# Zero products in six more gaps of TensorE in the first and last experts' phases of an eight-core transformer kernel

## The chip, the cores and the metric

The kernel runs on all 8 cores of one Trainium2 chip. Each core takes one sequence of the batch and works alone; nothing is exchanged between cores. The metric is the device time of one execution in microseconds (us), set by the slowest core. The times shown are the median of several runs, and one further execution was recorded with the hardware profiler.

## The reference

The input is `[8, 512, 128]`, float32. Four layers follow each other, each an attention block and a feed-forward block with a residual sum and a layer norm after each block. Cut to what matters here:

```python
x = _layernorm(x + _L0_attn_ref(...)); x = _layernorm(x + _L0_ffn_ref(...))   # experts, hidden 352
x = _layernorm(x + _L1_attn_ref(...)); x = _layernorm(x + _L1_ffn_ref(...))   # dense
x = _layernorm(x + _L2_attn_ref(...)); x = _layernorm(x + _L2_ffn_ref(...))   # experts, hidden 64
x = _layernorm(x + _L3_attn_ref(...)); x = _layernorm(x + _L3_ffn_ref(...))   # experts, hidden 512

# _L0_ffn_ref: every expert e of 8, coefficient zero where a token did not choose it
h = jax.nn.silu(xe @ w1[e]) * (xe @ w3[e])
out = out + h @ w2[e] * m
# _L3_ffn_ref
h = new_gelu(x_flat @ w1[e].T + b1[e])
output = output + cw[:, e:e + 1] * (h @ w2[e].T + b2[e])
```

## The kernel before

The program is eight phases, one after the other, in the order of the reference; between two phases all engines of a core meet. Each engine has its own instruction list, written by hand, and semaphores join them. The change touches two phases: the first experts' phase (`experts0_phase`) and the last one (`experts3_phase`). The second experts' phase is left as it is.

All large products are made in three parts: data and weight are each split into a high and a low part (`_hi`, `_lo`, type float32r), and `product` (L737 to L739) issues three matmuls of 128 x 512 into one PSUM bank.

**The first experts' phase.** The hidden columns of all 8 experts are cut into 22 units of 128 columns (`UNITS0`). For unit k, `first(k)` makes the gate and up products (6 matmuls into a `g_bank` and a `u_bank`), VectorE scales both by the token's coefficient (`scale`, L1082 and L1083), ScalarE applies silu, GpSimd multiplies, ScalarE writes the high part (`hi_part`, L1004) and VectorE the low part (`lo_part`, L1087). `second(k)` then adds the unit's down product, 3 matmuls, into one bank for the whole phase, `out_bank`: its accumulation group opens at unit 0 and closes at unit 21. TensorE runs `second` six units behind `first` (`LAG` = 6), so the loop has 28 steps, and its last six (k = 22 to 27) hold only `second(16)` to `second(21)`. Four units' gate and up products are made ahead of the loop, while the routing is computed. After the loop VectorE adds the residual (`acc`), TensorE transposes the result back (L972), and the layer norm follows on VectorE and GpSimd.

All eight PSUM banks are in use. In places where TensorE has nothing to do the kernel issues products of a zero tile (`keep_clock_up`, L70 to L73: bfloat16, 128 x 512). They need a bank that holds nothing: `out_bank` before its group opens, `c_bank[0]` after the transposes.

**The last experts' phase.** Its 32 units are 8 experts of 4. `first(k)` writes one of four `hid_bank`s, `second(k - 4)` adds into `out_bank[e % 2]`, one group for each expert. At step 10 the coefficient rows of expert 0 are made (`coefficient_rows`, L1485), which has to wait until VectorE has read the bias product out of the same `c_bank` (`base_read`, L1640). At the end VectorE adds the last expert (L1598), TensorE transposes (L1517), and the rows are normed and stored.

Of the kernel before, what the change touches and what calls it, by code (L numbers as in the profile page):

```python
# [14 lines left out]
P = 128  # L15
# [54 lines left out]
def keep_clock_up(nc, bank, const, times):  # L70

    for _ in range(times):
        nc.tensor.matmul(bank, const["zeros"][:, 0:P], const["zeros"][:, :], start=True, stop=True)  # L73


def attention_phase(nc, semaphores, name, x_sb, cats, params, const, causal, alibi, pre_norm, residual, prefetch,
# [602 lines left out]
E8 = 8  # L679
HID0, UNITS0 = 352, E8 * 352 // P  # L680
# [149 lines left out]
def experts0_phase(nc, semaphores, x_sb, weights, const, small, I):  # L830
# [5 lines left out]
    with ctx:  # L836
# [6 lines left out]
        def sem(label):  # L843
            return semaphores.new(f"m0_{label}")
# [7 lines left out]
        _, views = in_weights(weights, I, MOE0)  # L852
        raw = views["m0_w"].rearrange("p (u c) -> p u c", u=UNITS0)
        kind_of, kinds = units_of_experts(HID0, UNITS0)
        KINDS = len(kinds)
# [22 lines left out]
        g_bank, u_bank, c_bank = ([pb(f"{n}_bank{i}") for i in range(2)] for n in "guc")  # L878
        misc, out_bank = pb("misc"), pb("out_bank")
# [9 lines left out]
        hid_psum, early_read, c_psum, c_ready = sem("hid_psum"), sem("early_read"), sem("c_psum"), sem("c_ready")  # L889
# [18 lines left out]
        @block.tensor  # L908
        def _(pe):
            def first(k):  # L910

                wait_weights(pe, k)
                if 2 <= k < EARLY + 2:
                    pe.wait_ge(early_read, min(k - 1, EARLY))
                elif k >= EARLY + 2:
                    pe.wait_ge(scaled, k - 1)
                for bank, at in ((g_bank, GATE), (u_bank, UP)):
                    m = product(nc, bank[k % 2][:, :], w_parts, x_parts, (slice(None), k % WRING, at),
                                (slice(None), slice(None)), True, True)
                m.then_inc(hid_psum, 1)  # L920

            def coefficient_rows(n):

                if n >= 2:
                    pe.wait_ge(c_ready, n - 1)
                if n == KINDS // 2:
                    pe.wait_ge(pick_ready, 2)
                for i, part in enumerate(coefT_parts):
                    m = nc.tensor.matmul(c_bank[n % 2][:, :], pick[:, n, :], part[:, :], start=(i == 0), stop=(i == 1))
                m.then_inc(c_psum, 1)  # L930

            def second(k):
                pe.wait_ge(hid_lo, k + 1)
                product(nc, out_bank[:, :], w_parts, hid[k % HRING], (slice(None), k % WRING, DOWN),
                        (slice(None), slice(None)), k == 0, k == UNITS0 - 1).then_inc(hid_used, 1)

            for t in range(NT):
                m = nc.tensor.transpose(misc[:, t * P:(t + 1) * P], x_sb[:, t, :], ident[:, :])
            m.then_inc(xT_psum, 1)
            keep_clock_up(nc, out_bank[:, :], const, 3)  # L940
            pe.wait_ge(*const["small_loaded"])
            pe.wait_ge(xT_ready, 1)
            for t in range(NT):
                m = nc.tensor.matmul(logits[:, t, :], xT[:, t * P:(t + 1) * P], router[:, :], start=True, stop=True)
            m.then_inc(logits_psum, 1)
            keep_clock_up(nc, out_bank[:, :], const, 2)
            pe.wait_ge(x_parts_ready, 1)
            for k in range(EARLY):
                first(k)

            pe.wait_ge(coef_ready, 1)
            for t in range(NT):
                m = nc.tensor.transpose(misc[0:E8, t * P:(t + 1) * P], coef[:, t, :], ident[:, :])
            m.then_inc(coefT_psum, 1)
            keep_clock_up(nc, out_bank[:, :], const, 10)
            pe.wait_ge(pick_ready, 1)
            pe.wait_ge(coefT_parts_ready, 1)
            ahead = 0
            for k in range(EARLY, UNITS0 + LAG):
                for _ in range(2):  # L960
                    if ahead < KINDS and first_unit[ahead] <= k + 1:
                        coefficient_rows(ahead)
                        ahead += 1
                if k == LAG:
                    keep_clock_up(nc, out_bank[:, :], const, 12)
                if k < UNITS0:
                    first(k)
                if k >= LAG:
                    second(k - LAG)
            pe.wait_ge(acc_ready, 1)  # L970
            for t in range(NT):
                nc.tensor.transpose(y_banks[t][:, 0:D], acc[:, t * P:(t + 1) * P], ident[:, :]).then_inc(y_psum, 1)  # L972
            pe.wait_ge(c_ready, KINDS)
            keep_clock_up(nc, c_bank[0][:, :], const, 18)

        @block.scalar
# [388 lines left out]
def experts3_phase(nc, semaphores, x_sb, weights, const, small, I, out, stored):  # L1365
# [4 lines left out]
    with ctx:  # L1370
# [12 lines left out]
        _, views = in_weights(weights, I, MOE3)  # L1383
# [18 lines left out]
        hid_bank, out_bank = [pb(f"hid_bank{i}") for i in range(4)], [pb(f"out_bank{i}") for i in range(2)]  # L1402
        misc, c_bank = pb("misc"), pb("c_bank")
# [44 lines left out]
        @block.tensor  # L1448
        def _(pe):
            def first(k):  # L1450

                e, i = k // HT3, k % HT3
                if k >= 4:
                    wait_hi(pe, k - 4)
                    pe.wait_ge(lo_ready, k - 3)
                if i == 0:
                    wait_weights(pe, e, 0)
                product(nc, hid_bank[k % 4][:, :], w1, x_parts, (slice(None), e % WRING, slice(i * P, (i + 1) * P)),
                        (slice(None), slice(None)), True, True).then_inc(hid_psum, 1)

            def second(k):
                e, i = k // HT3, k % HT3
                if i == 0 and e >= 2:
                    pe.wait_ge(out_read, e - 1)
                if i == 0:
                    wait_weights(pe, e, 1)
                wait_hi(pe, k)
                pe.wait_ge(lo_ready, k + 1)
                m = product(nc, out_bank[e % 2][:, :], w2, hid[e % 2][i], (slice(None), e % WRING, slice(i * D, (i + 1) * D)),
                            (slice(None), slice(None)), i == 0, i == HT3 - 1)  # L1470
                if i == HT3 - 1:
                    m.then_inc(out_psum, 1)

            def coefficient_rows(e):

                if e == 0:
                    pe.wait_ge(pick_ready, 1)
                    pe.wait_ge(coefT_parts_ready, 1)
                    pe.wait_ge(base_read, 1)
                else:  # L1480
                    pe.wait_ge(c_ready, e)
                if e < 2:
                    keep_clock_up(nc, c_bank[:, :], const, 2)
                for n, part in enumerate(coefT_parts):
                    m = nc.tensor.matmul(c_bank[:, :], pick[:, e, :], part[:, :], start=(n == 0), stop=(n == 1))  # L1485
                m.then_inc(c_psum, 1)

            for t in range(NT):
                m = nc.tensor.transpose(misc[:, t * P:(t + 1) * P], x_sb[:, t, :], ident[:, :])
            m.then_inc(xT_psum, 1)  # L1490
            keep_clock_up(nc, c_bank[:, :], const, 5)
            pe.wait_ge(xT_ready, 1)
            pe.wait_ge(*const["small_loaded"])
            for t in range(NT):
                m = nc.tensor.matmul(logits[:, t, :], xT[:, t * P:(t + 1) * P], router[:, :], start=True, stop=True)
            m.then_inc(logits_psum, 1)
            keep_clock_up(nc, c_bank[:, :], const, 4)
            pe.wait_ge(x_parts_ready, 1)
            for k in range(UNITS + HT3):
                if k < UNITS:  # L1500
                    first(k)
                if k == 8:

                    pe.wait_ge(coef_ready, 1)
                    for t in range(NT):
                        m = nc.tensor.transpose(misc[0:E8, t * P:(t + 1) * P], coef[:, t, :], ident[:, :])
                    m.then_inc(coefT_psum, 1)
                if k == 9:
                    pe.wait_ge(coefT_ready, 1)
                    nc.tensor.matmul(c_bank[:, :], b2[:, :], coefT[:, :], start=True, stop=True).then_inc(base_psum, 1)  # L1510
                if k >= HT3:
                    second(k - HT3)
                if k >= 10 and (k % HT3 == 2 or k == 11):
                    coefficient_rows(0 if k == 10 else k // HT3 - 1)
            pe.wait_ge(acc_ready, 1)
            for t in range(NT):
                nc.tensor.transpose(hid_bank[t][:, 0:D], acc[:, t * P:(t + 1) * P], ident[:, :]).then_inc(y_psum, 1)  # L1517
# [674 lines left out]
```

## Time and profile before

| | us |
|---|---|
| median of 3 runs | 479.89 (479.43 to 480.88) |
| the profiled execution, its own time | 480.89 |
| its span, first to last instruction, slowest core (core 6) | 479.0 |
| spans of the eight cores | 474.1 to 479.0 |
| TensorE matmul busy, core 6 | 428.8 (90%) |
| VectorE, ScalarE, GpSimd busy, core 6 | 293.1, 265.4, 163.7 |
| mean granted TensorE clock, core 6 | 0.981 |

A granted clock of 1.00 is 2.4 GHz, one of 0.50 is 1.2 GHz, and a value in between is the mean over a stretch that had both. The end of a matmul is modelled in the profile: back-to-back matmuls overlap in it, so the distance between two starts tells the pace, and the duration of one doesn't.

### The profile page before, as it was taken

Reading aid. Unit: us, or ns where it says so; the run is one execution under the profiler, and the core shown is the slowest. Engines: PE = TensorE matmul, PEld = TensorE weight load, DVE = VectorE, ACT = ScalarE, POOL = GpSimd, SP = SyncE. Lnnn points to the kernel's source line nnn. Section 1 sums busy time; section 2 is a strip of 40 time slices with the busy share of each in tenths; the row PEclk is TensorE's granted clock in tenths of the full one; section 3 lists DMA queues with packets and bytes.
Section 4 is the critical chain, followed back from the end, with each engine's and each line's share of the span. In section 5 each row is a group of like instructions: output and inputs, shape, how many; then the busy total and the mean of one; then the engine's idle time right before and its main releaser. Section 6 shows DMA issues by size and latency. Waiting matters only on the chain. (4 is left out here: it accounts for less than half of the span.)

```text
span 479.0 us, 8728 instructions; the slowest of 8 cores (474.1 to 479.0 us)
## 1 busy us (share of the span) xinstructions
PE 428.8 (90%) x2286; PEld 276.2 (58%) x2301; DVE 293.1 (61%) x637; ACT 265.4 (55%) x499; POOL 163.7 (34%) x209
## 2 busy tenths in 40 slices
PE   7899999896999979899889989888889998879992
PEld 2664553453666637766547754564577754546761
DVE  6587771459699846666254214666667724656675
ACT  1477667286666615766647430373376762846670
POOL 4300002159699402023414301073224351755300
PEclk9999999999799989999999999999999999999996
DMA  7436910000000008350000002000648100000000
GB/s 217 146 71 194 316 48 1 1 1 1 1 1 0 3 0 263 97 213 2 2 1 1 1 2 82 0 2 0 212 112 293 68 2 2 1 1 0 3 0 22
DMA packets 17206, 28.53 MB, mean 60 GB/s; under 512 B 2660, under 2 KB 14448, under 8 KB 16520
## 3 DMA queue, kind: packets, MB, share of 16 engines
q1 hardware_dynamic: 16724, 27.26, 17.8%
q10 hardware_dynamic: 436, 0.73, 0.6%
q8 instruction: 21, 0.34, 0.3%
q14 instruction: 25, 0.20, 0.2%
HBM read 15.92 MB, written 0.26 MB: 34 GB/s over the span
## 5 line engine op out<-in xcount | busy, mean ns | idle before, releaser
L647 DVE TENSOR_REDUCE a_maxima<-a_banks 128x1 f32<-128x512 f32 (+1 forms) x160 | 95.9, 633 | 35.5 <-PE a_banks L326 25.2
L502 ACT ACTIVATE a_probs<-a_banks 128x512 f32<-128x512 f32 (+2 forms) x160 | 82.2, 564 | 34.1 <-PE a_banks L346 32.0
L323 PE MATMUL a_banks<-a_k_maskT,a_qT 128*128 128x512 f32 (+1 forms) x160 | 68.4, 432 | 0.0
L346 PE MATMUL a_banks<-a_q_shiftT,a_k_maskT 128*128 128x512 f32 (+1 forms) x192 | 65.2, 377 | 3.2 <-ACT a_q_shiftT L496 3.0
L548 POOL TENSOR_SCALAR_AFFINE_SELECT a_probs<-a_probs 128x128 f32<-128x128 f32 (+1 forms) x84 | 27.5, 332 | 65.6 <-ACT a_probs L502 64.3
L323 PEld LDWEIGHTS a_banks<-a_k_maskT,a_qT 128*128 128x128 f32 x160 | 30.4, 190 | 22.7 <-issue 21.5
L364 PE MATMUL a_banks<-a_probs,v_heads 128*32 128x512 f32 (+3 forms) x384 | 39.0, 496 | 0.0
L346 PEld LDWEIGHTS a_banks<-a_q_shiftT,a_k_maskT 128*128 128x128 f32 x192 | 34.3, 190 | 8.1 <-issue 6.4
L73 PE MATMUL a_banks<-zeros 128*128 128x512 bf16 x132 | 34.2, 401 | 1.2 <-PEq L2115 0.8
L1054 POOL TENSOR_TENSOR m_up<-m_gate,m_up 128x512 f32<-128x512 f32 x21 | 29.6, 1414 | 7.9 <-ACT m_gate L1034 7.7
L1636 DVE TENSOR_TENSOR m_hid_lo<-m_hid_bank,m_hid_hi 128x512 fp32r<-128x512 f32 x32 | 21.6, 687 | 17.1 <-ACT m_hid_hi L1529 15.9
L1548 ACT ACTIVATE m_hid_bank<-m_hid_bank,m_b_sb 128x512 f32<-128x512 f32 x32 | 21.2, 664 | 14.8 <-PE m_hid_bank L739 14.7
L1046 POOL TENSOR_TENSOR m_w_lo<-weights,m_w_hi 128x384 fp32r<-128x384 f32 x20 | 25.8, 1297 | 9.9 <-ACT m_w_hi L981 9.9
L737 PE MATMUL m_out_bank<-m_hid_hi,m_w_hi 128*128 128x512 f32 x59 | 24.6, 416 | 3.6 <-DVE m_hid_lo L1087 1.8
L1004 ACT ACTIVATE m_hid_hi<-m_up 128x512 fp32r<-128x512 f32 x22 | 13.9, 631 | 19.4 <-PE m_out_bank L739 14.6
L738 PE MATMUL m_out_bank<-m_hid_lo,m_w_hi 128*128 128x512 f32 x59 | 23.7, 401 | 0.0
L739 PE MATMUL m_out_bank<-m_hid_hi,m_w_lo 128*128 128x512 f32 x59 | 23.6, 399 | 0.0
L326 PE MATMUL a_banks<-mask_qk_sb,ident_b_sb 128*128 128x128 f32 (+1 forms) x96 | 23.2, 242 | 0.0
L1087 DVE TENSOR_TENSOR m_hid_lo<-m_up,m_hid_hi 128x512 fp32r<-128x512 f32 x22 | 22.4, 1030 | 0.9 <-ACT m_hid_hi L1004 0.9
L73 PEld LDWEIGHTS a_banks<-zeros 128*128 128x128 bf16 x137 | 13.6, 102 | 15.9 <-issue 5.3
L1579 POOL TENSOR_TENSOR m_w_lo<-weights,m_w_hi 128x512 fp32r<-128x512 f32 x15 | 20.0, 1339 | 7.5 <-ACT m_w_hi L1522 5.8
L633 DVE RECIPROCAL a_r_sum<-a_banks 128x16 f32<-128x16 f32 x12 | 3.1, 256 | 28.4 <-PE a_banks L264 28.4
(360 smaller groups left out, 940.4 us busy)
## 6 DMA issues: line engine op xcount, KB each, us to landing
a_k_maskT<-zeros SPq DMA_DIRECT2D x9, 1024.0 KB, 8.1
weights<-in_m_w SPq DMA_DIRECT2D x1, 4224.0 KB, 16.8
weights<-in_m_w SPq DMA_DIRECT2D x2, 2048.0 KB, 12.5
a_k_maskT<-a_kT SPq DMA_DIRECT2D x36, 64.0 KB, 2.0
weights<-in_f_h SPq DMA_DIRECT2D x2, 1024.0 KB, 8.4
weights<-in_m_w SPq DMA_DIRECT2D x1, 960.0 KB, 4.6
a_tables<-in_rope ACTq DMA_DIRECT2D x1, 512.0 KB
a_tables<-in_rope SPq DMA_DIRECT2D x1, 512.0 KB, 4.0
```

The source lines that it names most:

```text
L73: nc.tensor.matmul(bank, const["zeros"][:, 0:P], const["zeros"][:, :], start=True, stop=True)
L323: m = nc.tensor.matmul(out, qT[g][:, t * P:(t + 1) * P], k_maskT[g][:, j:j + heads, 0:k_len[t]], start=True, stop=not on_pe)
L346: m = nc.tensor.matmul(bank, k_maskT[g][:, j, kt * P:(kt + 1) * P], q_shiftT[pair % 2][:, S - lens[kt]:S], start=True, stop=not masked_on_ ...
L364: m = nc.tensor.matmul(banks[R * j:R * j + R, ACC, S - lens[kt]:S], v_heads[:, kt, g * HG + j, :], probs[:, n % RING, at:at + lens[kt]], s ...
L502: nc.scalar.activation(probs[:, n % RING, 0:width], banks[:, st_bank[n], 0:width], ACT.Exp, scale=exp_scale).then_inc(exp_done, 1)
L548: nc.gpsimd.affine_select(first, first, pattern=[[0, len(at)], [1, P]], compare_op=ALU.is_ge, fill=0.0, base=0, channel_multiplier=-1).the ...
L647: m = V.tensor_reduce(maxima[pair % 2][:, t, blocks[0][1] % 2:blocks[-1][1] % 2 + 1], bank[:, 0:len(blocks) * k_len[t]].rearrange("p (j k) ...
L737: nc.tensor.matmul(out, wh[at_w], xh[at_x], start=start, stop=False)
L738: nc.tensor.matmul(out, wh[at_w], xl[at_x], start=False, stop=False)
L739: return nc.tensor.matmul(out, wl[at_w], xh[at_x], start=False, stop=stop)
L1046: nc.gpsimd.tensor_tensor(w_parts[1][:, k % WRING, :], raw[:, k, :], w_parts[0][:, k % WRING, :], ALU.subtract).then_inc(w_lo_pool, 1)
L1054: nc.gpsimd.tensor_tensor(up[k % RING][:, :], gate[k % RING][:, :], up[k % RING][:, :], ALU.mult).then_inc(gated_done, 1)
```

## The change

It adds zero products in six places. A second helper adds them without opening or closing an accumulation group: it adds zeros to what the bank already sums up.

```diff
+def keep_clock_up_adding(nc, bank, const, times):
+
+    for _ in range(times):
+        nc.tensor.matmul(bank, const["zeros"][:, 0:P], const["zeros"][:, :], start=False, stop=False)
...
                 if k == LAG:
-                    keep_clock_up(nc, out_bank[:, :], const, 12)
+                    keep_clock_up(nc, out_bank[:, :], const, 30)
+                if k >= UNITS0:
+                    keep_clock_up_adding(nc, out_bank[:, :], const, 4)
                 if k < UNITS0:
                     first(k)
                 if k >= LAG:
                     second(k - LAG)
+            pe.wait_ge(c_ready, KINDS)
+            keep_clock_up(nc, c_bank[0][:, :], const, 4)
             pe.wait_ge(acc_ready, 1)
             for t in range(NT):
                 nc.tensor.transpose(y_banks[t][:, 0:D], acc[:, t * P:(t + 1) * P], ident[:, :]).then_inc(y_psum, 1)
-            pe.wait_ge(c_ready, KINDS)
             keep_clock_up(nc, c_bank[0][:, :], const, 18)
...
                 if k >= HT3:
                     second(k - HT3)
+                if k == 10:
+                    keep_clock_up_adding(nc, out_bank[1][:, :], const, 10)
                 if k >= 10 and (k % HT3 == 2 or k == 11):
                     coefficient_rows(0 if k == 10 else k // HT3 - 1)
+            pe.wait_ge(c_ready, E8)
+            keep_clock_up(nc, c_bank[:, :], const, 9)
             pe.wait_ge(acc_ready, 1)
             for t in range(NT):
                 nc.tensor.transpose(hid_bank[t][:, 0:D], acc[:, t * P:(t + 1) * P], ident[:, :]).then_inc(y_psum, 1)
```

The text names four places: **the start** (18 more zero products at step 6 of the first experts' phase), **the tail** (24 in its last six steps, and 4 between the last unit and the transposes), **step 10** of the last experts' phase (10), and **the end** (9).

TensorE's order in the tail, before; the rows stand from the last unit of `first` on, each a matmul with the bank that it writes:

```order
L739 MATMUL m_u_bank<-m_xT_hi,m_w_lo 128x512
L737 MATMUL m_out_bank<-m_hid_hi,m_w_hi 128x512
L738 MATMUL m_out_bank<-m_hid_lo,m_w_hi 128x512
L739 MATMUL m_out_bank<-m_hid_hi,m_w_lo 128x512
L737 MATMUL m_out_bank<-m_hid_hi,m_w_hi 128x512
L738 MATMUL m_out_bank<-m_hid_lo,m_w_hi 128x512
L739 MATMUL m_out_bank<-m_hid_hi,m_w_lo 128x512
```

And of the changed kernel from the same row on (its lines are numbered six higher here):

```order
L745 MATMUL m_u_bank<-m_xT_hi,m_w_lo 128x512
L743 MATMUL m_out_bank<-m_hid_hi,m_w_hi 128x512
L744 MATMUL m_out_bank<-m_hid_lo,m_w_hi 128x512
L745 MATMUL m_out_bank<-m_hid_hi,m_w_lo 128x512
L79 MATMUL m_out_bank<-zeros 128x512 x4
L743 MATMUL m_out_bank<-m_hid_hi,m_w_hi 128x512
L744 MATMUL m_out_bank<-m_hid_lo,m_w_hi 128x512
L745 MATMUL m_out_bank<-m_hid_hi,m_w_lo 128x512
L79 MATMUL m_out_bank<-zeros 128x512 x4
```

Four zero products stand ahead of every unit of `second` from the 17th on, six times in all, and ahead of the wait for that unit's low part.

In the last experts' phase, TensorE around step 10 in the changed kernel (before, the row of L79 isn't there):

```order
L743 MATMUL m_out_bank<-m_hid_2_hi,m_w_hi 128x512
L744 MATMUL m_out_bank<-m_hid_2_lo,m_w_hi 128x512
L745 MATMUL m_out_bank<-m_hid_2_hi,m_w_lo 128x512
L79 MATMUL m_out_bank<-zeros 128x512 x10
L73 MATMUL m_c_bank<-zeros 128x512 x2
L1494 MATMUL m_c_bank<-m_coefT_hi,m_pick 128x512
L1494 MATMUL m_c_bank<-m_coefT_lo,m_pick 128x512
```

The ten stand between the last matmul that has its data and the wait for `base_read`, which is on the first of the two older zero products.

## Rows read from the trace of the kernel before

**Rows 1.** The cores: span and mean granted clock of each.
```profile
core 0: 475.8 us, clock 0.987
...
core 2: 478.0 us, clock 0.980
...
core 6: 479.0 us, clock 0.981
```

**Rows 2.** Windows of core 6: stretch, length, busy of PE, PEld, DVE, ACT, POOL, PEclk, DMA.
```profile
118.80:128.00 9.20, 9.15 (x23) 5.99 (x24) 6.89 (x10) 5.61 (x11) 5.88 (x4) 0.63 0.00 1
128.00:163.00 35.00, 35.00 (x140) 24.87 (x140) 31.16 (x41) 23.63 (x44) 30.62 (x24) 1.00 0.00 1
...
169.00:178.00 9.00, 7.53 (x30) 3.55 (x32) 3.62 (x15) 0.58 (x2) 1.01 (x1) 0.81 0.00 0
```

**Rows 3.** Windows of core 0, the stretch after the start.
```profile
118.60:128.00 9.40, 9.37 (x31) 6.39 (x32) 6.84 (x11) 6.80 (x13) 6.17 (x5) 0.82 0.00 1
```

**Rows 4.** Windows of core 2, last experts' phase after step 10.
```profile
424.00:434.00 10.00, 10.00 (x23) 5.74 (x24) 4.75 (x7) 3.03 (x5) 3.71 (x4) 0.54 0.00 0
```

**Rows 5.** Timeline, core 6, the start: start us, us, engine, operation, [idle before <-releaser].
```profile
112.00 2.54 PE L73 MATMUL m_out_bank<-zeros 128*128 128x512 bf16 x11 [0.16 <-issue]
...
118.85 0.47 PE L737 MATMUL m_g_bank<-m_xT_hi,m_w_hi 128*128 128x512 f32 x1 [4.32 <-DVE m_up L1083]
```

**Rows 6.** Timeline, core 6, the tail and the hand-over to the next phase.
```profile
163.19 0.39 PE L737 MATMUL m_out_bank<-m_hid_hi,m_w_hi 128*128 128x512 f32 x1
...
168.85 0.47 PE L737 MATMUL m_out_bank<-m_hid_hi,m_w_hi 128*128 128x512 f32 x1 [0.95 <-DVE m_hid_lo L1087]
...
169.38 0.40 PE L739 MATMUL m_out_bank<-m_hid_hi,m_w_lo 128*128 128x512 f32 x1
...
170.72 0.41 PE L972 MATMUL m_g_bank<-ident_sb,m_gate 128*128 128x128 f32 x2 [0.94 <-DVE m_gate L1124]
...
171.69 5.23 PE L73 MATMUL m_c_bank<-zeros 128*128 128x512 bf16 x17 [0.22 <-issue]
...
177.22 0.63 PE L264 MATMUL a_banks<-ident_sb,x_sb 128*128 128x128 f32 x4 [0.30 <-PEq L836]
```

**Rows 7.** Timeline, core 0, the same places.
```profile
118.63 0.47 PE L737 MATMUL m_g_bank<-m_xT_hi,m_w_hi 128*128 128x512 f32 x1 [4.31 <-DVE m_up L1083]
...
168.92 0.41 PE L972 MATMUL m_g_bank<-ident_sb,m_gate 128*128 128x128 f32 x2 [0.94 <-DVE m_gate L1124]
...
173.93 0.63 PE L264 MATMUL a_banks<-ident_sb,x_sb 128*128 128x128 f32 x4 [0.50 <-PEq L836]
```

**Rows 8.** Timeline, core 5, second experts' phase: four zero products between other matmuls.
```profile
321.60 1.04 PE L73 MATMUL m_out_bank<-zeros 128*128 128x512 bf16 x4
...
322.90 0.39 PE L1223 MATMUL m_u_bank<-m_coefT_lo,m_pick 8*128 8x512 f32 x1
```

**Rows 9.** Timeline, core 1, last experts' phase: four zero products, then products.
```profile
404.01 1.02 PE L73 MATMUL m_c_bank<-zeros 128*128 128x512 bf16 x4
...
405.11 0.39 PE L738 MATMUL m_hid_bank<-m_xT_lo,m_w_hi 128*128 128x512 f32 x1
```

**Rows 10.** Timeline, core 6, step 10.
```profile
428.44 0.38 PE L73 MATMUL m_c_bank<-zeros 128*128 128x512 bf16 x1 [2.41 <-DVE m_misc L1640]
```

**Rows 11.** Timeline, core 0, last experts' phase: first transposes, coefficient rows of expert 6.
```profile
401.58 0.63 PE L1489 MATMUL m_misc<-ident_sb,x_sb 128*128 128x128 f32 x4 [0.91 <-PEq L85]
...
460.32 0.50 PE L1485 MATMUL m_c_bank<-m_coefT_hi,m_pick 8*128 8x512 f32 x1
```

**Rows 12.** Timeline, core 2, the same two places.
```profile
400.77 0.63 PE L1489 MATMUL m_misc<-ident_sb,x_sb 128*128 128x128 f32 x4 [0.91 <-PEq L85]
...
462.54 0.50 PE L1485 MATMUL m_c_bank<-m_coefT_hi,m_pick 8*128 8x512 f32 x1
```

**Rows 13.** Timeline, core 6, the end.
```profile
471.79 1.09 PE L1517 MATMUL m_hid_bank<-ident_sb,m_acc 128*128 128x128 f32 x4 [2.10 <-DVE m_acc L1598]
```

**Rows 14.** Timeline, core 0, the end.
```profile
468.80 0.63 PE L1517 MATMUL m_hid_bank<-ident_sb,m_acc 128*128 128x128 f32 x4 [2.08 <-DVE m_acc L1598]
```

## The prediction

> **What bounds the kernel now.** I read first the list of cores, then TensorE's clock and waits in windows of the slowest core, then the timelines of the four places on that core and on others. The list of cores shows that the time is that of core 6, with core 2 1.0 us behind it, and that the cores with the lowest mean clock are the longest [rows 1]. The cores do the same work, so what separates them is where the clock fell.
>
> On core 6 it fell after the start: the mean is 0.63 over 9.20 us, which is (1 - 0.63) x 2 x 9.20 = 6.8 us at 1.2 GHz. It fell again at the end of the phase: (1 - 0.81) x 2 x 9.00 = 3.4 us [rows 2]. On core 0 the start has (1 - 0.82) x 2 x 9.40 = 3.4 us [rows 3]. Core 2 has (1 - 0.54) x 2 x 10.00 = 9.2 us of it after step 10 [rows 4]. Each time TensorE had stood idle just before or shortly before: 4.32 us at the start [rows 5], the waits of the tail [rows 6], 2.41 us at step 10 [rows 10].
>
> Between the start and the tail TensorE is the bound of this phase: busy 35.00 of 35.00 us, where VectorE has 31.16 and GpSimd 30.62 [rows 2]. The two cores' timelines agree with that. From the first matmul of `first(6)` to the transposes core 6 takes 170.72 - 118.85 = 51.87 us [rows 5, 6] and core 0 takes 168.92 - 118.63 = 50.29 us [rows 7]. The difference, 1.58 us, is the price of a second 3.4 us at half clock: half of 3.4 would be 1.7.
>
> **The start: 18 more zero products.** Eleven zero products take 2.54 us and four take 1.04 [rows 5, 8], so one takes (2.54 - 1.04) / 7 = 0.215 us. The twelfth starts at 112.00 + 10 x 0.215 = 114.15, the thirtieth at 118.02, and TensorE is free at 118.24. VectorE releases `first(6)` at 118.85 [rows 5]. So they cost nothing by 0.6 us. If VectorE were that much sooner, each would cost 0.215. What they should bring is the clock: TensorE then has no idle time left ahead of `first(6)` but 0.6 us. Both stretches of core 6 go, 2 x 1.58 = 3.16 us, and on core 0 its one, 1.58 us. I take the first stretch to cost what the second does, since TensorE runs without a wait in both. Below it is bounded by 0 (if another engine sets the pace just then), above by 1.7.
>
> Will the rest of the chain follow? Everything that `second` needs passes VectorE and GpSimd. They have 3.8 and 4.4 us free in those 35 us, and the gain is 3.16 at most, so I take all of it.
>
> **The tail: 24 zero products on the path.** Here the cover ends. From the first matmul of `second(16)` to the last of `second(21)` core 6 takes 169.38 - 163.19 = 6.19 us [rows 6], with 18 matmuls, hence 17 steps. A step is 405.11 - 404.01 - 4 x 0.215 = 0.24 us [rows 9]. That is 4.0 us of work, so only 2.2 us are idle. The new ones take 24 x 0.215 = 5.16 us. They stand in TensorE's queue ahead of each unit, whether its data is there or not. The new length is 4.0 + 5.16 = 9.16 us, the delay 2.97 us. The waits for the low parts are over by then, since the last of them ended at 168.85 [rows 6]. Queued behind are `acc`, the transposes, the norm and the whole next phase, which all move by as much.
>
> Changing between zero and other products may cost as well. One row shows none: four zero products and a step in 1.10 us [rows 9] is what 4 x 0.215 + 0.24 gives. Another shows 322.90 - 321.60 = 1.30 us for the same count [rows 8], 0.20 more. But there the matmul that follows has 8 rows instead of 128. I take 0, because the tail's products have the form of the first. The upper bound is 6 x 0.20 = 1.2 us.
>
> The four ahead of the transposes take 0.86 us. Between the last product's start and the transposes there are 170.72 - 169.38 = 1.34 us, less one step of 0.24, so 1.10 are free. They cost 0, 0.2 at most.
>
> The Trainium skill, TensorE: Matmul & The Clock Gate, section on the back-to-back issue gap, has another pace for a stream of weight loads and matmuls of 512 columns: about 131 ns each. By it the 24 would take 3.1 us and the delay would be 0.9 us, the core's span 475.1. The rows give 0.215 us for exactly this pair of operations, and they decide.
>
> **The hand-over.** From the transposes to the next phase's first matmul core 6 takes 177.22 - 170.72 = 6.50 us, because the 18 zero products behind the transposes run at half clock (17 of them in 5.23 us) and end last [rows 6]. Core 0, at full clock, takes 173.93 - 168.92 = 5.01 [rows 7]. With TensorE busy through the tail, core 6 gets 1.49 us back. Core 0 gets nothing.
>
> **Step 10: ten zero products.** They take 2.15 us and the gap is 2.41 [rows 10], so they cost nothing. Core 6 kept its clock here and gains nothing. Core 2 takes 462.54 - 400.77 = 61.77 us for what core 0 does in 460.32 - 401.58 = 58.74 [rows 11, 12]. It gains at least 3.03. Core 0 may gain a little too; I take 0.
>
> **The end: nine.** They take 1.94 us in a gap of 2.10 [rows 13], and cost 0 at full clock; at half clock (0.43 each) they would need 3.9 and delay the end by 1.8. From the transposes to the last instruction core 6, whose clock had just fallen, takes 479.0 - 471.79 = 7.21 us; core 0, which still had it, takes 475.8 - 468.80 = 7.00 [rows 1, 13, 14]. Gain 0.21.
>
> **The sum.** Core 6: 479.0 - 3.16 + 2.97 - 1.49 - 0.21 = 477.1. Core 0: 475.8 - 1.58 + 2.97 = 477.2. Core 2: 478.0 - 1.58 + 2.97 - 3.03 = 476.4. So the cores draw together: the slow one gains 1.9 us and the fast one loses 1.4. The slowest stands at 477.2. The profiled execution's time lies 480.89 - 479.0 = 1.89 above its span, which gives 479.1, 0.37% under it. But that execution was the slowest of those known. Against the median of 479.89 it is 0.8 us, 0.16%, and a measurement of this kernel can tell about 0.3% (1.4 us) from no change.
>
> **The rivals.**
> *The clock falls anyway (slower).* If idle time at the start isn't what lowers it, or zero products don't hold it, core 6 keeps its 3.16 us and still pays the tail: 479.0 + 2.97 - 1.49 - 0.21 = 480.3, time 482.2. If the hand-over isn't mended either it is 483.7. It becomes slower than the median by 0.3% once less than about 0.9 us of the 3.16 come back. Against it: the clock came back on core 6 while hardly anything but zero products ran (171.69 to 177) [rows 2, 6]. Chance 0.12.
> *Changes between zero and other products cost 0.2 us each group.* Time 480.3. Chance 0.15, no change that can be told.
> *GpSimd or VectorE takes over as the bound.* GpSimd's 30.62 us are close. If half of the 3.16 is lost, the tail's waits grow and hide some zero products. Core 6 then ends at up to 478.7, time 480.6. Chance 0.10.
> *The tail's products cost less.* If they pack closer among other products, 0.13 us each, the delay is 3.1 - 2.2 = 0.9 and the time 477.0. No row shows such a pace. This is the skill's rule above as a case of this kernel. Chance 0.03.
> *The gains are larger.* The first half-clock stretch may cost up to 1.7, and all cores might be a few tenths sooner at the start, as `first(6)` differs by 0.2 us between cores 0 and 6 [rows 5, 7]: time 478.0 to 478.4. Chance 0.12.
> The forecast itself, 478.5 to 479.8, has the remaining 0.48.
>
> **How the numbers follow.** I predict 479.1 us. The range is 477.7 to 481.2: it takes in the two costs above it and the larger gains below, and leaves out most of the falling clock. Faster by over 0.3% means under 478.45. The larger gains, the closer pace and a part of the forecast's lower edge, helped by a baseline that itself moved between 479.43 and 480.88, make 0.27. Slower by over 0.3% means above 481.3: the falling clock and a little of the others, 0.14. The rest, 0.59, is no change that can be told.
>
> **What would show it.** In the profile after: the clock at 1.00 from the start to the transposes on all cores; `first(6)` to the transposes in about 51.7 us on every core, instead of 50.3 to 51.9; the transposes to the next phase in 5.0 us everywhere; no wait before `second(21)`; four zero products 0.86 us apart from the next product; spans of the cores within about 2.5 us of each other. A clock below 1.00 between 118 and 126 would make the forecast wrong, as would a tail longer than 9.7 us.

## The result and the profile after

The changed kernel takes 479.04 us (median of 18 runs, 478.31 at the lowest). The kernel before, run beside it, takes 480.20 (18 runs, 479.38 at the lowest). The ratio is 0.9978, with a 95% interval from 0.9967 to 0.9988: 0.2% faster. The interval excludes 1, so a small gain is there, but it is less than the 0.3% that the prediction took as the bound for telling a change. The profiled execution took 479.8 us. Single executions took up to 519 us, with the cores of one die slowed; no ratio or reading here rests on them.

The cores of the changed kernel, to be held against [rows 1]:

```profile
core 0: 475.3 us, clock 0.997
core 1: 474.6 us, clock 0.998
core 2: 477.9 us, clock 0.990
...
...
core 7: 474.8 us, clock 0.998
```

The slowest core came down from 479.0 to 477.9 us, and the fastest rose from 474.1 to 474.6. Windows of core 2, the slowest, with columns as in [rows 2]: the opening of the program, then the places of [rows 2 to 4].

```profile
5.00:12.00 7.00, 5.87 (x18) 2.24 (x18) 4.49 (x19) 0.52 (x1) 1.22 (x3) 1.00 0.92 270
118.80:128.00 9.20, 8.75 (x35) 5.91 (x34) 8.40 (x14) 7.50 (x16) 7.80 (x6) 1.00 0.00 1
128.00:162.00 34.00, 34.00 (x137) 23.67 (x136) 31.21 (x41) 22.89 (x43) 31.27 (x24) 1.00 0.00 1
162.00:171.30 9.30, 9.30 (x42) 4.88 (x40) 4.21 (x7) 3.08 (x4) 0.00 (x0) 1.00 0.00 1
171.30:177.00 5.70, 5.14 (x28) 2.73 (x28) 2.81 (x13) 0.52 (x1) 1.01 (x1) 1.00 0.00 0
427.00:437.00 10.00, 9.26 (x36) 5.41 (x34) 5.61 (x9) 5.11 (x9) 3.74 (x4) 1.00 0.00 0
```

The clock, 0.63, 0.81 and 0.54 in [rows 2, 4], is 1.00 in each of these windows. In those from 118.80 on it is so on all eight cores. TensorE's timeline of core 2 (start, duration, operation, idle time before), first the start, which answers to [rows 5], then the tail and the hand-over ([rows 6, 7]), step 10 ([rows 10]) and the end ([rows 13]):

```profile
112.50 6.65 PE L73 MATMUL m_out_bank<-zeros 128*128 128x512 bf16 x30
119.61 0.47 PE L743 MATMUL m_g_bank<-m_xT_hi,m_w_hi 128*128 128x512 f32 x1 [0.45 <-DVE m_up L1092]
...
160.89 1.04 PE L79 MATMUL m_out_bank<-zeros 128*128 128x512 bf16 x4
161.57 0.58 PE L743 MATMUL m_out_bank<-m_hid_hi,m_w_hi 128*128 128x512 f32 x1
161.99 0.39 PE L744 MATMUL m_out_bank<-m_hid_lo,m_w_hi 128*128 128x512 f32 x1
...
162.46 1.04 PE L79 MATMUL m_out_bank<-zeros 128*128 128x512 bf16 x4
...
170.05 0.40 PE L745 MATMUL m_out_bank<-m_hid_hi,m_w_lo 128*128 128x512 f32 x1
170.29 1.04 PE L73 MATMUL m_c_bank<-zeros 128*128 128x512 bf16 x4
171.39 0.41 PE L982 MATMUL m_g_bank<-ident_sb,m_gate 128*128 128x128 f32 x2
...
171.86 4.05 PE L73 MATMUL m_c_bank<-zeros 128*128 128x512 bf16 x18
176.40 0.63 PE L270 MATMUL a_banks<-ident_sb,x_sb 128*128 128x128 f32 x4 [0.49 <-PEq L842]
...
425.06 2.33 PE L79 MATMUL m_out_bank<-zeros 128*128 128x512 bf16 x10
...
427.93 0.49 PE L1494 MATMUL m_c_bank<-m_coefT_hi,m_pick 8*128 8x512 f32 x1
...
468.80 2.10 PE L73 MATMUL m_c_bank<-zeros 128*128 128x512 bf16 x9
470.91 0.63 PE L1530 MATMUL m_hid_bank<-ident_sb,m_acc 128*128 128x128 f32 x4
```

The wait of 4.32 us ahead of `first(6)` is now 0.45, and the waits of the tail are filled. One unit of the tail takes 162.46 - 160.89 = 1.57 us. That is four zero products and three others, 4 x 0.215 + 3 x 0.235.

Where the time went is seen from four stretches of each core's timeline. The opening is the start of the first transposes of keys and queries, early in the program.

| us, lowest to highest of eight cores | before | after |
|---|---|---|
| the opening | 16.63 to 18.74 | 16.63 to 18.92 |
| `first(6)` to the transposes | 50.20 to 51.89 | 51.78 to 51.82 |
| the transposes to the next phase | 5.01 (4 cores), 6.50 (4) | 5.01 |
| last experts' phase, first transposes to the coefficient rows of expert 6 | 58.19 to 61.77 | 58.08 to 58.21 |

Three of the four now are the same on all cores. But the first of them is the same at its old upper end: what the clock gave back there, the tail's zero products took. And the opening, which no term of the prediction holds, differs by 2.3 us between cores.

### The profile page after: what moved, and what is told of

It reads as the page before. It is cut to its first block and busy times, and to the rows that moved or that the text cites. A ratio compares the mean times of both kernels' runs of the same rounds, so it can differ in the third digit from the quotient of the medians.

```text
span 477.9 us, 8874 instructions; the slowest of 8 cores (474.6 to 477.9 us)
## 1 busy us (share of the span) xinstructions
PE 441.0 (92%) x2366; PEld 281.4 (59%) x2366; DVE 292.6 (61%) x637; ACT 265.5 (56%) x499; POOL 164.4 (34%) x209
```

## The experiments

Twelve runs of eleven kernels. The diffs show each against the kernel that is named with it, cut to the lines that matter. The changed kernel adds zero products at five points of the program (one of them is passed six times), and the experiments take them one by one. "Before" is the kernel before, run beside them: 479.53, 479.59 and 479.70 us. Four kernels ran without such a comparison (e5, e6, e7 and e8: 484.22, 477.65, 480.02 and 477.05 us), and only their timelines are used.

### Each half alone

`e1_start_only`, from the kernel before:

```diff
                 if k == LAG:
-                    keep_clock_up(nc, out_bank[:, :], const, 12)
+                    keep_clock_up(nc, out_bank[:, :], const, 30)
```

> The kernel before with 30 instead of 12 zero products at step 6 of the first experts' phase, nothing else. Theory of the prediction: the clock holds at 1.00 after the start, so first(6) to the transposes takes about 48.8 us on every core (50.3 less 1.55; before 50.2 to 51.9), and the hand-over still takes 5.0 or 6.5 us. Time 1.5 to 3 us under before, about 478. Rival (the clock after the start doesn't hang on this gap, the gain came from the other zero products): 50.2 to 51.9 us and half-clock stretches after 117 as before, time as before. Rival (the first half-clock stretch was not TensorE's to lose): 50.2 us on all cores.

Measured: 477.57 us, ratio 0.9945 (0.9927 to 0.9964). `first(6)` to the transposes takes 48.76 to 48.83 us on every core, with no half clock at the start. At the hand-over it remains on three cores. Core 2:

```profile
165.47 0.41 PE L972 MATMUL m_g_bank<-ident_sb,m_gate 128*128 128x128 f32 x2 [0.94 <-DVE m_gate L1124]
...
165.96 5.72 PE L73 MATMUL m_c_bank<-zeros 128*128 128x512 bf16 x18
171.98 0.63 PE L264 MATMUL a_banks<-ident_sb,x_sb 128*128 128x128 f32 x4 [0.30 <-PEq L836]
```

Its 18 zero products take 5.72 us where they take 4.05 at full clock. So the start's 18 bring 1.4 to 1.6 us on cores with one stretch at 1.2 GHz and 3.1 on those with two (50.20 to 50.37, and 51.88, down to 48.8).

`e2_tail_only`, the changed kernel without the other three places:

```diff
                 if k == LAG:
-                    keep_clock_up(nc, out_bank[:, :], const, 30)
+                    keep_clock_up(nc, out_bank[:, :], const, 12)
...
-                if k == 10:
-                    keep_clock_up_adding(nc, out_bank[1][:, :], const, 10)
...
-            keep_clock_up(nc, c_bank[:, :], const, 9)
```

> The kernel before with the 24 adding zero products in the tail and the 4 ahead of the transposes, nothing else. Theory: they lie on the path, first(6) to the transposes grows by 2.97 us to 53.3 (one half-clock stretch) or 54.9 (two), the hand-over takes 5.0 us everywhere. Time 1.5 to 3 us over before, about 482.3. Rival (adding zero products slip into the waits, or the low parts come late anyway): 50.3 to 51.9, and the time is 1 to 1.5 us under before by the mended hand-over.

Measured: 481.94 us, ratio 1.0051 (1.0033 to 1.0069). `first(6)` to the transposes is 53.20 to 56.05 us. The lowest, 53.20, is 3.0 above the 50.20 of before. The highest is more than expected: that core, core 1, had 10.2 us at half clock after the start, three times what a core with one stretch has. The hand-over is 5.01 on all eight cores. Unlooked for, step 10 now has a stretch at half clock on all eight (before: on four). Alone, the tail is a loss of 2.4 us. The start is a gain of 2.0.

### The 24 zero products of the tail

`e3_no_tail24` takes them out of the changed kernel and keeps the four ahead of the transposes:

```diff
-                if k >= UNITS0:
-                    keep_clock_up_adding(nc, out_bank[:, :], const, 4)
```

> The changed kernel without the 24 zero products in the tail; the 4 ahead of the transposes stay. Theory: first(6) to the transposes 48.8 us; the hand-over takes 5.0 us on cores that keep their clock and 6.5 on those that lose it, as the tail's waits are open again. Time between 479.0 - 3.0 = 476.1 and 477.6. Rival (without them the clock falls in the tail itself and takes the gain back): 51 us or more, time about 479.

Measured: 476.35 us, ratio 0.9930 (0.9916 to 0.9944). Core 1:

```profile
162.68 0.40 PE L745 MATMUL m_out_bank<-m_hid_hi,m_w_lo 128*128 128x512 f32 x1
164.03 0.47 PE L743 MATMUL m_out_bank<-m_hid_hi,m_w_hi 128*128 128x512 f32 x1 [0.95 <-DVE m_hid_lo L1094]
...
164.81 1.04 PE L73 MATMUL m_c_bank<-zeros 128*128 128x512 bf16 x4
165.91 0.41 PE L980 MATMUL m_g_bank<-ident_sb,m_gate 128*128 128x128 f32 x2
...
166.38 4.05 PE L73 MATMUL m_c_bank<-zeros 128*128 128x512 bf16 x18
170.92 0.63 PE L270 MATMUL a_banks<-ident_sb,x_sb 128*128 128x128 f32 x4 [0.50 <-PEq L842]
```

The wait of 0.95 us ahead of `second(21)` is back, and the clock holds all the same. From `first(6)` to the transposes it is 48.76 to 48.83 us on all cores. The hand-over is 5.01 on all, where I expected 6.5 on some: that part missed. So the 24 cost 51.80 - 48.79 = 3.0 us on every core and hold nothing that the four do not hold.

`e4_tail_at_waits` adds zero products only where the tail waits:

```diff
-                if k >= UNITS0:
+                if k in (LAG + 17, LAG + UNITS0 - 1):
                     keep_clock_up_adding(nc, out_bank[:, :], const, 4)
```

> The changed kernel with adding zero products in only two of the tail's six steps, four ahead of second(17) and four ahead of second(21), where TensorE waited before; 16 fewer. Theory: 4 x 0.215 = 0.86 us fit into waits of about 1.0 and 1.1 us, so first(6) to the transposes is 48.8 to 48.9 us and the hand-over 5.0 us on every core. Time 479.0 - 2.9 = 476.1, 0.6% under the changed kernel. Rival (it is the dense 24 that hold the clock, eight don't): hand-over of 6.5 us on some cores, time as without any, 476.1 to 477.6. Rival (zero products cost more than their 0.215 us each in this place): 49.5 us or more.

Measured: 476.46 us, ratio 0.9927 (0.9909 to 0.9944), and 48.78 to 48.82 us. Eight that stand in a wait cost nothing; without them it is the same.

Its repetition is `e10_again`:

> The version with zero products at the tail's two waits once more, beside the one with two more at the head: 476.1 to 476.7 as in its first timing, 0.7% under the kernel before.

Measured: 475.12 us, ratio 0.9907 (0.9887 to 0.9926), less than expected. Single executions of this kernel lie in two groups, and the median falls into one or the other: of the twelve in e4 and e10, four are at 474.4 to 474.6 us with the slowest core at 472.5 to 472.7, and eight at 475.8 to 476.7 with the slowest at 473.9 to 474.7.

`e5_tail_doubled` puts eight instead of four ahead of each unit:

```diff
-                    keep_clock_up_adding(nc, out_bank[:, :], const, 4)
+                    keep_clock_up_adding(nc, out_bank[:, :], const, 8)
```

> The changed kernel with 48 instead of 24 adding zero products in the tail, eight ahead of each unit. Theory (no cover is left behind the first 2.2 us): first(6) to the transposes 51.8 + 24 x 0.215 = 57.0 us on every core. Rival (the tail was still partly waiting for the low parts): less than 56.5.

Core 1:

```profile
160.49 1.90 PE L79 MATMUL m_out_bank<-zeros 128*128 128x512 bf16 x8
162.03 0.58 PE L743 MATMUL m_out_bank<-m_hid_hi,m_w_hi 128*128 128x512 f32 x1
...
162.93 1.90 PE L79 MATMUL m_out_bank<-zeros 128*128 128x512 bf16 x8
```

A unit takes 2.44 us instead of 1.57, so four more take 0.87. `first(6)` to the transposes is 56.95 or 56.96 us on five cores and 57.02 or 57.03 on three; 24 more cost (56.95 - 51.80) / 24 = 0.215 us each. Nothing but their own length counts.

### The four ahead of the transposes, and the ten at step 10

`e6_no_four` is `e3_no_tail24` without the four, and without the nine at the end (the diff shows the four):

```diff
             pe.wait_ge(c_ready, KINDS)
-            keep_clock_up(nc, c_bank[0][:, :], const, 4)
```

> The changed kernel with the zero products of the start and of step 10 alone: without the 24, without the 4 ahead of the transposes and without the 9 at the end. Theory (the 4 ahead of the transposes keep the clock over the hand-over): some of the eight cores take 6.5 us for it again, as 3 of 8 did with the start alone. Rival (the few zero products there don't matter, it was chance): 5.0 us on all eight. first(6) to the transposes 48.8 either way; from the transposes at the end to the last instruction up to 7.2 us against 7.0.

Half clock at the hand-over on four cores. Core 0:

```profile
167.96 0.44 PE L979 MATMUL m_g_bank<-ident_sb,m_gate 128*128 128x128 f32 x2 [0.94 <-DVE m_gate L1130]
...
169.04 5.11 PE L73 MATMUL m_c_bank<-zeros 128*128 128x512 bf16 x17 [0.22 <-issue]
174.46 0.63 PE L270 MATMUL a_banks<-ident_sb,x_sb 128*128 128x128 f32 x4 [0.30 <-PEq L842]
```

Without the four (the kernel before, e1, e6) it fell there on 4, 3 and 4 of 8 cores. With them it fell on none of 8 in any profile, with 24, 48, 8 or no zero products in the tail. That settles which of the two holds the clock. At the end, without the nine, the four cores that had fallen at the hand-over need 7.21 or 7.22 us from the transposes to the last instruction and the other four 7.02 to 7.04, as expected.

`e7_no_ten` is `e4_tail_at_waits` without the ten:

```diff
-                if k == 10:
-                    keep_clock_up_adding(nc, out_bank[1][:, :], const, 10)
```

> The version with zero products at the tail's two waits, without the ten of step 10. Theory (the 2.4 us gap lets the clock fall on some cores): on some of the eight the last experts' phase takes 58.7 to 61.8 us from its first transposes to the coefficient rows of expert 6, against 58.2 with the ten. Rival (the gap alone doesn't lower it): 58.2 on all eight.

Five of eight cores fall at step 10, where with the ten none does. Core 1, in the windows' columns, and its timeline:

```profile
422.00:432.00 10.00, 10.00 (x28) 6.10 (x27) 4.76 (x7) 3.81 (x7) 3.71 (x4) 0.66 0.00 0
```

```profile
421.80 0.59 PE L73 MATMUL m_c_bank<-zeros 128*128 128x512 bf16 x2 [2.19 <-DVE m_misc L1651]
```

The clock falls after a wait of 2.19 us. The stretch of the last experts' phase takes 60.39 us there, 2.3 more than on a core that kept its clock (58.11), and 61.76 us on core 6, whose half clock lasted 10.2 us: 3.6 more.

### The start beyond its gap, and the head of the phase

`e8_start_38`, from `e4_tail_at_waits`:

```diff
                 if k == LAG:
-                    keep_clock_up(nc, out_bank[:, :], const, 30)
+                    keep_clock_up(nc, out_bank[:, :], const, 38)
```

> The version with zero products at the tail's two waits, with 38 instead of 30 at the start. Theory (30 end 0.6 us before the wait does): the last eight take 1.72 us, 0.6 of it covered, so first(6) starts 1.1 us later after the twelfth zero product than with 30, and the time from first(6) to the transposes stays 48.8 or falls a little, since the engines behind get ahead. Every core's span about 1.1 us longer. Rival (TensorE is not the bound just after the start, another engine's work absorbs it): the spans grow by less than 0.5 us.

The first zero product to `first(6)` takes 118.35 - 110.33 = 8.02 us on core 1 here and 116.92 - 109.84 = 7.08 on core 1 of e4. With 0.11 more behind it (48.89 against 48.78) the eight cost 1.05 us. Thirty leave 7.08 - 30 x 0.215 = 0.63 us from the last one's turn to `first(6)`, and 8 x 0.215 - 0.63 is 1.09: by this two more would have been free, and no more.

The profile after also shows a stretch at half clock at the head of the phase, on cores 2 and 6. `e9_after_logits` puts four instead of two zero products there, on top of e4:

```diff
             m.then_inc(logits_psum, 1)
-            keep_clock_up(nc, out_bank[:, :], const, 2)
+            keep_clock_up(nc, out_bank[:, :], const, 4)
```

> The version with zero products at the tail's two waits, with 4 instead of 2 zero products behind the router's products at the head of the first experts' phase, where half-clock stretches beginning between 92 and 97 us are left on some cores (they make first(6) start at up to 119.6 instead of 116.8). Theory: the two more take 0.43 us ahead of first(0), of which a later wait of 0.8 us on ScalarE covers most, and fewer cores lose the clock there; the slowest core is up to 2 us sooner, time about 475. Rival (the stretches come from the phase change and the router's products of 8 columns, and two more don't prevent them): as many cores with a stretch there as without the two, time 476.4 or a few tenths more.

Measured: 476.42 us, ratio 0.9930 (0.9915 to 0.9946), no better than e4. Its one profile has no stretch there. The stretch was worth little: from the phase's first transposes to `first(6)` it is 26.05 and 26.08 us on cores 6 and 2 of the changed kernel and 25.49 on core 1, so 0.6 us. The theory that it makes the slow cores fell: five of e9's six executions still have their slowest core at 474.4 to 474.7 us.

### The opening of the program

What makes them is older. Core 1 of the changed kernel, the fastest:

```profile
5.71 3.83 PE L73 MATMUL a_banks<-zeros 128*128 128x512 bf16 x17 [0.70 <-PEq L2128]
9.82 0.63 PE L270 MATMUL a_banks<-ident_sb,a_x_plus_bias 128*128 128x128 f32 x4 [0.28 <-DVE a_x_plus_bias L573]
...
16.75 0.51 PE L269 MATMUL a_banks<-ident_r,k_cat 128*128 128x128 f32 x4 [1.10 <-DVE k_cat L628]
```

and core 2, the slowest:

```profile
6.14 6.05 PE L73 MATMUL a_banks<-zeros 128*128 128x512 bf16 x17 [1.13 <-PEq L2128]
12.03 0.60 PE L270 MATMUL a_banks<-ident_sb,a_x_plus_bias 128*128 128x128 f32 x4
...
18.92 0.51 PE L269 MATMUL a_banks<-ident_r,k_cat 128*128 128x128 f32 x4 [1.10 <-DVE k_cat L628]
```

with two of its weight loads:

```profile
6.52 0.15 PEld L73 LDWEIGHTS a_banks<-zeros 128*128 128x128 bf16 x1 [0.28 <-issue]
6.95 0.15 PEld L73 LDWEIGHTS a_banks<-zeros 128*128 128x128 bf16 x1 [0.28 <-issue]
```

The same 17 zero products of the first attention phase, which the change does not touch, take 3.83 us on the one and 6.05 on the other. There they end last: the transposes behind them have no wait of their own and start 2.2 us later, 0.4 of it because the inputs landed later (VectorE's first read of the loaded `ident_sb` is at 5.18 us on core 1 and at 5.61 on core 2). The other 1.8 is half pace. Up to 10.36 us their weight loads stand 0.43 us apart, where 0.215 is full pace, although the windows' clock column shows 1.00 over 5 to 12 us. Here the spacing is what can be trusted. In the kernel before, core 6 had it too (6.24 us, transposes at 11.84, against 9.71 on core 5).

The Trainium skill, TensorE: Matmul & The Clock Gate, section on the back-to-back issue gap, gives 512 / 1.2, or 427 ns, for an isolated product of 512 columns at the lower clock, and 216 ns at the upper one. The 0.43 and 0.215 us of the trace agree.

The late opening goes with the wait ahead of the 17 (0.70 us on core 1, 1.13 on core 2, between an earlier block of zero products and these). In the twelve profiles whose opening is as in the kernel before, 96 cores in all, the transposes start by 10.38 us on the 49 cores whose wait is at most 0.66 us. Of the 47 with a longer wait 19 start them at 11.1 to 12.2, and the other 28 by 10.71. So no late opening came without a longer wait, and a longer wait doesn't always bring one. Nine of the twelve profiles have a core with a late opening; those of e2, e4 and e10 have none.

`e11_opening_10` is `e4_tail_at_waits` with

```diff
-                keep_clock_up(nc, banks[:, IDLE_BANK, :], const, 17)
+                keep_clock_up(nc, banks[:, IDLE_BANK, :], const, 10)
```

> The kernel with four zero products ahead of the two waits of the tail (476.46 and 475.12 us in its two measurements), with 10 instead of 17 zero products at the opening of the first attention phase. In the runs so far these 17 take 3.83 us on some cores and up to 6.5 on others, and where they take 6.05 the transposes behind them start at 12.03 us instead of about 10.25. Theory (the opening's half pace decides the slowest core): at half pace ten take 10 x 0.43 = 4.3 us and end at about 10.4, so the first transposes start by 10.5 us on every core whose loads come by 6.2; the transposes of the queries and keys start by 17.5 instead of up to 19.1; the slowest span is 472.5 to 473.3, the time 474.4 to 475.2 in nearly every run, ratio about 0.990. Rival A (the idle time behind the ten, about 1.9 us, lowers the clock at once): the projections at 11.5 us run at half pace, a core loses 1.6 us there, time 476 to 477. Rival B (something else makes the slow cores): spans as before, 471.8 to 474.7.

Measured: 475.65 us, ratio 0.9913 (0.9900 to 0.9927), spans up to 474.0. Core 2:

```profile
6.15 2.32 PE L73 MATMUL a_banks<-zeros 128*128 128x512 bf16 x10 [1.13 <-PEq L2128]
10.26 0.63 PE L270 MATMUL a_banks<-ident_sb,a_x_plus_bias 128*128 128x128 f32 x4 [1.79 <-DVE a_x_plus_bias L573]
...
11.91 3.62 PE L386 MATMUL a_banks<-a_w_qkv,a_xT 128*128 128x256 f32 x8 [0.37 <-ACT a_xT L450]
...
18.84 0.51 PE L269 MATMUL a_banks<-ident_r,k_cat 128*128 128x128 f32 x4 [1.10 <-DVE k_cat L628]
```

The transposes start by 10.26 us on all cores, as the theory had it. But behind the wait of 1.79 us the projections run at half pace (3.62 us instead of 1.97), on cores 0 and 2. That is rival A of the expectation, though the time is lower than it said. From e4 and e10 this kernel can't be told apart by its time.

`e12_idle_9` is `e4_tail_at_waits` with zero products that reach up to the opening:

```diff
                 pe.wait_ge(zeros_set, 1)
-                keep_clock_up(nc, idle_bank[:, :], const, 7)
+                keep_clock_up(nc, idle_bank[:, :], const, 9)
```

> The same kernel with four zero products ahead of the two waits of the tail, with 9 instead of 7 zero products in the very first block, before the inputs are there. The 7 start at 1.87 us at half pace (0.43 us each) and end at about 5.0; the 17 of the opening start at 5.6 to 6.6. Theory (the idle time between the two, 0.6 to 1.6 us, is what keeps or brings half pace in the opening): nine end at about 5.8, at most 0.2 us later than the earliest start so far, the 17 run at 3.83 to 4.2 us on every core, no first transposes later than 10.8, time 474.5 to 475.3. Rival (the pace rises by itself some time after TensorE began, whatever lies between): the 17 still take 5.5 to 6.5 us on cores whose loads land at 5.9 to 6.2, and the time stays at 475.1 to 476.5.

Measured: 474.70 us, ratio 0.9896 (0.9881 to 0.9911), the lowest of this study, though its interval overlaps those of e10 and e11. Its cores, and the opening on core 4, the latest:

```profile
core 0: 472.7 us, clock 0.995
...
core 4: 472.7 us, clock 0.996
...
core 7: 471.9 us, clock 0.997
```

```profile
1.88 4.00 PE L73 MATMUL idle_bank<-zeros 128*128 128x512 bf16 x9 [1.88 <-DVE zeros L2150]
6.18 4.66 PE L73 MATMUL a_banks<-zeros 128*128 128x512 bf16 x17 [0.30 <-PEq L2128]
10.67 0.60 PE L270 MATMUL a_banks<-ident_sb,a_x_plus_bias 128*128 128x128 f32 x4
```

The wait ahead of the 17 is 0.30 us on every core. They take 3.83 to 4.66 us, a little over the 4.2 expected: on four cores the first three to five still run at half pace. The first transposes start by 10.67 us, and the opening ends at 16.64 to 17.57. Seven of the eight cores start the 17 at 5.78 us or later, and none of them is late, where 16 of the 33 that start them so late are in the twelve profiles. That is one profile, though, and e4's own has no opening later than 17.36. More weighs the slowest core of each execution: 472.6 to 472.9 us in the four of e12 whose times lie at 474.5 to 474.9, where eight of the twelve of e4 and e10 had 473.9 to 474.7. That the late opening made those eight isn't shown, since none of them was profiled, but it is likely: e3, which differs from e4 by eight zero products that cost nothing, has in its profile (476.35 us) the slowest core at 474.5 us with its opening at 18.92.

## Why the prediction was right, and where it was not

**The forecast** was 479.1 us against 479.04, and the range and "no change that can be told", by its own bound of 0.3%, held. Against the median of before the forecast was 0.8 us, and 1.2 were measured.

**The start** held. The 18 cost nothing: from the phase's first transposes to `first(6)` is 25.49 us on core 0 before and 25.50 after. They brought 1.4 to 1.6 and 3.1 us, for 1.58 and 3.16: the first stretch costs about what the second does, as it was taken.

**The tail** held: 2.97 us forecast, 3.0 measured against e3. (17 steps of the prediction's 0.24 are 4.08 us, not 4.0, which would have made it 3.05; at the measured 0.235 they are 4.0.) Its length on core 2 is 170.05 - 160.89 = 9.16 us. Within a unit the first product is recorded 161.57 - 160.89 = 0.68 us behind the first zero product, not 0.86 as forecast, and the next one 0.42 behind it; the unit as a whole takes the 1.57 us of the sum. The four ahead of the transposes cost nothing: from the last product to the transposes it is 171.39 - 170.05 = 1.34 us, as before. A zero product costs 0.215, changing between them and others costs nothing, and the six low parts are never waited for. The pace of about 131 ns of the Trainium skill, TensorE: Matmul & The Clock Gate, section on the back-to-back issue gap, isn't seen in any of these streams.

**The hand-over** held in size (6.50 to 5.01), but the credit was misplaced. The prediction has core 6 get its 1.49 us back "with TensorE busy through the tail". e3 and e6 show that the four products ahead of the transposes do it, and the 24 are not needed. This is the step that would have misled a reader who had to decide what to keep: it ties a cost of 3.0 us to a gain that costs nothing.

**Step 10** held for core 2 (3.03 at least, 3.58 measured) and was set too low for the cores 0, 3 and 4, which gained 0.5 to 0.6 where I took 0. That the ten fit was closer than I read it. The row of [rows 10] shows one of the two older zero products, since the record of the first is missing, and its wait of 2.41 us holds that one too. Where both are recorded the wait is 2.19 (2.18 to 2.19 on six cores of before), so 2.15 us of zero products fitted by 0.04, not by 0.26. **The end** cost nothing. Core 2 needs 477.9 - 470.91 = 7.0 us from the transposes to the last instruction, as core 0 did before; core 6 needed 7.2.

**The sum** held as a number, in part by luck, and one premise under it did not: that what separates the cores is where the clock fell in the rows shown. The opening had put 2.1 us on core 6 before any of them (18.74 against 16.63 us) and 1.9 on core 0. Since the change leaves that as it was, it stands on both sides of the subtraction and the sum comes out. The luck is that most executions have some core with such a delay (nine of the twelve profiles), whichever core it is; nothing in the prediction asked for it. The slowest cores of the 16 executions under 480 us after have spans of 476.4 to 478.1, with 477.2 in the middle, which is the sum's 477.2. But the forecast that the cores would stand within 2.5 us of each other missed. They lie 3.3 apart, and of that the opening has 2.2, the head 0.6 and the untouched second experts' phase most of the rest.

**The rivals.** A clock that falls anyway: no, none of the four places shows one. A cost of changing: no. GpSimd or VectorE as the bound: no, VectorE is busy 31.21 of 34.00 us and GpSimd 31.27, and the stretch is 51.8 us on every core. A closer pace: no. Larger gains: only the few tenths of step 10.

**Where the gain went.** On a core that ran at half clock once at the start and at the hand-over, the kept clock brings 1.4 + 1.5 us, and on core 6, with a second stretch at the start, 3.1 + 1.5. The 24 take 3.0 back on every core. Without them the same clock gives 476.35 (e3), and with the opening's wait filled too 474.70 (e12), 1.0% under the kernel before.

**Open** is why one core falls and another doesn't when both run the same instructions with the same gaps. e7's cores 1 and 2 both wait 2.19 us at step 10, and only core 1 falls. Why step 10 falls on all eight cores in e2 is open too, and so are the stretches in the second experts' phase, a phase that nothing here changes. The profile after has them on five cores, at 309 to 327 us, e5's on five, those of e4 and e7 on two, those of e9 and e10 on one, and those of before and the other seven on none. They cost up to 0.7 us by the time from the hand-over to the last experts' phase (228.1 on core 4, 227.4 on core 1), and nothing was tried on them.

## What to carry to other kernels

Fill a gap of TensorE up to its end and not beyond: a zero product in a wait was free here, and one on the path cost its full 0.215 us, on every core. Ask of each group of zero products by itself what it holds: here four did what 24 more were credited with. Where a bank holds a running sum, adding zeros with neither end of the group set makes the gap reachable, so count the idle time first and place products only in the waits. And compare cores from the first instruction on: a few microseconds in which zero products themselves run at half pace can set the slowest core, and they delay whatever stands behind them.

## What the runs showed of the hardware

- Stretches at 1.2 GHz came behind short waits: 0.95 and 0.94 us at the tail (e6), 2.19 at step 10 (e7), 1.79 at the opening (e11), and in each case on some cores only.
- A stretch at half clock costs by what is in it: 1.4 to 1.6 us among the dense products of the first experts' phase, after step 10 0.6 for 3.4 us of half clock, 2.3 for 6.8 us and 3.6 for 10.2 us (58.7, 60.4 and 61.8 us for 58.1, e7), 1.5 at the hand-over, and 0.6 at the head of the phase, where a wait of 0.80 us (core 1 after) takes part of it in.
- The clock column can miss half pace at the very start of a program: 1.00 over 5 to 12 us on core 2 after, with weight loads 0.43 us apart.
- Eight cores with dense products kept 1.00 through 34 us each, at 0.235 us per product of 512 columns.
